# Five x buffers, the forget product in the determinant's buffer, and a new order of every engine's work

## The chip, the cores and the metric

One core of one Trainium2 chip runs the kernel. The metric is the device time of one execution in microseconds; the kernel before takes 7217.87 us (median of 3 runs, 7214.93 to 7221.66).

## The reference, cut to what matters

The input x is 16 images of 128 x 128 positions with 128 channels, that is 64 complex numbers per position. A layer norm gives xn. Three gates are sigmoids or a softplus of xn times a 128x128 matrix. The spectral parts A and B are Fourier sums of 7x7 taps, one complex number per position and channel, and B times x is the input of a recurrence of 16 steps:

```python
Bx_r = Br * x_r - Bi_ * x_i
Bx_i = Br * x_i + Bi_ * x_r
inp_r = delta[..., :c] * input_gate[..., :c] * Bx_r
...
def step(h_state, _):
    h_r, h_i = h_state
    Ah_r = Ar * h_r - Ai * h_i
    Ah_i = Ar * h_i + Ai * h_r
    return ((fg_r * Ah_r + inp_r, fg_i * Ah_i + inp_i), None)
```

The result is added to x, and a second stage (a layer norm, a batch norm and a recurrent sweep over the positions) follows on the sum.

## The kernel before, in words

The first stage goes through the 128 image rows (`ROWS`). One row holds 128 positions on the partitions and 16 images by 128 channels (128x2048 float32); half a row, or one 64-channel part of a whole row, is a tile of 128x1024.

The 16 steps of the recurrence are not run one by one. Each step is a 2x2 matrix with the same trace and determinant every time, so powers of it are polynomials in these two: TR1 (trace, L452), DT1 (determinant, L462), then TR2, DT2, TR4, DT4, the half sums HS1, HS2, HS4, and the coefficients NN, KK, K1 (L739 to L774 and L845 to L881, all on VectorE). TR1 is the sum of the two forget gates (FSUM) times a coefficient. DT1 is their product (FPROD, L493) times a coefficient (L462). Both products run on GpSimd, and so does HS2 minus DT2 (L490) and the two reciprocal roots of the layer norms (L487, L499, 128x16 each). Several sums are made by DMAs that add (`accum_op`), issued by GpSimd: FSUM (L494), TR2 (L467), HS1 (L482), KK (L507), the softplus SP (L503), and the four that add the result to x (L456, L459, L473, L478).

TensorE sums pairs of products through an identity (L283, L303: two products of 128x512, four matmul records each), multiplies for the gates (L315 to L436, four blocks each), turns blocks (L374 to L426) and sums the gram matrix of the second norm (L363, L379). ScalarE normalises (L519, L626, L643, L648, L619, L630), takes the gates out of PSUM (sigmoids, and Relu, Abs, Exp, Ln for the softplus) and squares. VectorE does the products with two inputs: B times x (L743, L759, L838, L842), A times the input (L806, L811, L876, L879), the gate products out of PSUM (L762, L763, L785, L795, L829, L854, L855, L870), the statistics (L792 to L802 of x, L859 to L866 of the sum).

The order on each engine is written out by hand as a list, the same for each row, software-pipelined over four rows: in iteration r one engine works on parts of rows r, r-1, r-2 and r-3. Engines wait for each other by counting semaphores. The loop body holds 12 rows (L191 to L199); the first 12 rows and the last 8 lie outside the loop, so that the loop of 9 passes jumps back 8 times. x lives in four buffers `X[r % 4]`; row r is loaded (L240) once row r-4 has been stored (L248) and normalised (`lnx_ready`, L234). Setup vectors `bias_all` and `w_last` have buffers of their own.

## Time and profile before

| what | before |
|---|---|
| median of 3 runs | 7217.87 us |
| the profiled execution | 7215.73 us |
| its span | 7213.9 us |
| VectorE busy over the span | 6494.4 us (90%) |
| TensorE, ScalarE, GpSimd busy | 6157.3, 5854.8, 3388.2 us |
| mean granted TensorE clock | 0.935 |

The shares are means over two stages. The first one, over the image rows, ends near 5720 us; the second one has no GpSimd work. The timeline of one row and the groups of instructions by line say more than the shares.

### The profile page before, as it was taken

What the parts mean: (1) busy time and instruction counts of PE and PEld (TensorE: products, weight loads), DVE (VectorE), ACT (ScalarE), POOL (GpSimd) and SP (SyncE); (2) the same over time, 40 slices, a digit from 0 to 9 for tenths busy, and PEclk for the clock granted to TensorE, in tenths of its full rate; (3) what the DMA queues carried; (4) which work ended last, traced back from release to release, by engine and by line L of the source; (5) the groups of instructions that cost most, each with busy time, mean ns of one, the idle gap of its engine ahead of it and who ended that gap; (6) DMA issues with size and microseconds to landing.
All of it is one profiled execution on the core that took longest, in us unless ns stands there. A gap on an engine that the chain in (4) does not pass through costs nothing. (4 is left out here: it accounts for less than half of the span.)

```text
span 7213.9 us, 114284 instructions
## 1 busy us (share of the span) xinstructions
PE 6157.3 (85%) x32270; PEld 4453.6 (62%) x32270; DVE 6494.4 (90%) x14183; ACT 5854.8 (81%) x11639; POOL 3388.2 (47%) x1925
## 2 busy tenths in 40 slices
PE   6888888888888888888888888888888689999997
PEld 4555555555555555555555555555555478888886
DVE  7999999999999999999999999999999856666664
ACT  7999989989989989989989889889999555555553
POOL 4666656656556555656656656655666300000000
PEclk9999999999999999999999999999999899999998
DMA  6778778777778777878778777778778568888886
GB/s 131 172 169 172 171 163 172 173 165 168 171 162 173 172 161 172 171 162 172 171 161 172 174 163 171 169 162 172 171 170 172 131 158 201 202 202 202 202 201 136
DMA packets 1067129, 1232.34 MB, mean 171 GB/s; under 512 B 86608, under 2 KB 902736, under 8 KB 1033808
## 3 DMA queue, kind: packets, MB, share of 16 engines
q0 software_dynamic: 165888, 671.16, 49.0%
q1 hardware_dynamic: 900688, 554.81, 29.0%
q8 instruction: 225, 3.69, 0.2%
q14 instruction: 328, 2.69, 0.1%
HBM read 284.13 MB, written 270.53 MB: 77 GB/s over the span
## 5 line engine op out<-in xcount | busy, mean ns | idle before, releaser
L283 PE MATMUL ps_add<-prod_a,ident 128*128 128x512 f32 x2048 | 1277.3, 710 | 874.2 <-DVE prod_b L879 620.9
L283 PE MATMUL ps_add<-prod_b,ident 128*128 128x512 f32 x2048 | 1183.5, 663 | 0.0
L283 PEld LDWEIGHTS ps_add<-prod_a,ident 128*128 128x128 f32 x2048 | 384.4, 220 | 1130.6 <-issue 809.0
L1226 ACT ACTIVATE y_t<-ps_z,vec 128x256 f32<-128x256 f32 x1056 | 500.4, 474 | 455.8 <-PE ps_z L1160 455.8
L283 PEld LDWEIGHTS ps_add<-prod_b,ident 128*128 128x128 f32 x2048 | 447.9, 219 | 607.6 <-issue 607.6
L1303 DVE TENSOR_TENSOR out_half<-x_block,ps_out 128x512 f32<-128x512 f32 x512 | 351.7, 688 | 484.7 <-PE ps_out L1128 477.0
L452 POOL TENSOR_TENSOR trace<-forget_sum,coef 128x1024 f32<-128x1024 f32 x128 | 415.2, 3244 | 457.4 <-DVE k_coef L755 457.4
L1132 PE MATMUL ps_z<-ln_t,ws_t 128*128 128x256 f32 x2112 | 628.0, 379 | 1.4 <-ACT ln_t L1205 1.4
L1160 PE MATMUL ps_z<-y_t,v_t 128*128 128x256 f32 x2104 | 627.5, 380 | 0.0
L1290 DVE TENSOR_SCALAR ln_block<-x_block,norm 128x128 f32<-128x128 f32 x2112 | 578.2, 344 | 13.9 <-DMA x_block<-x_dram 9.8
L487 POOL TENSOR_TENSOR rstd_x<-var,minus_half 128x16 f32<-128x16 f32 x128 | 508.8, 3975 | 76.4 <-DVE var L728 76.2
L619 ACT ACTIVATE ln_x<-x_row,nmr_x,rstd_x 128x128 f32<-128x128 f32 x1024 | 408.0, 481 | 153.4 <-DVE nmr_x L884 153.4
L499 POOL TENSOR_TENSOR rstd_x<-var,minus_half 128x16 f32<-128x16 f32 x128 | 482.5, 3769 | 81.9 <-DVE var L728 81.9
L456 POOL DMA_DIRECT2D x_row<-prod_a x128 | 111.8, 873 | 816.8 <-DVE prod_a L780 802.8
L1132 PEld LDWEIGHTS ps_z<-ln_t,ws_t 128*128 128x128 f32 x2112 | 401.1, 190 | 56.0 <-ACT ln_t L1205 1.9
L1205 ACT ACTIVATE ln_t<-ps_in 128x512 f32<-128x512 f32 x528 | 301.3, 596 | 147.1 <-PE ps_in L1119 139.1
L630 ACT ACTIVATE ln_x<-x_row,nmr_x,rstd_x 128x128 f32<-128x128 f32 x1024 | 406.5, 480 | 0.0
L490 POOL TENSOR_TENSOR half<-half,det 128x1024 f32<-128x1024 f32 x128 | 379.4, 2964 | 39.8 <-ACT half L578 39.8
L462 POOL TENSOR_TENSOR det<-forget_prod,coef 128x1024 f32<-128x1024 f32 x128 | 345.5, 2699 | 0.0
L1160 PEld LDWEIGHTS ps_z<-y_t,v_t 128*128 128x128 f32 x2104 | 335.4, 191 | 11.8
L1119 PE MATMUL ps_in<-ident,ln_block 128*128 128x128 f32 x2112 | 298.4, 275 | 8.8 <-DVE ln_block L1290 8.4
L493 POOL TENSOR_TENSOR forget_prod<-forget 128x1024 f32<-128x1024 f32 x128 | 301.5, 2356 | 7.3 <-ACT forget L587 7.2
(228 smaller groups left out, 18466.7 us busy)
## 6 DMA issues: line engine op xcount, KB each, us to landing
x_block<-x_dram SPq DMA_DIRECT2D x264, 512.0 KB, 5.9
x_row<-in_x_dram SPq DMA_DIRECT2D x256, 512.0 KB, 5.4
soft<-soft_relu POOLq DMA_DIRECT2D x128, 1024.0 KB, 7.1
x_row<-prod_a POOLq DMA_DIRECT2D x256, 512.0 KB, 5.8
x_row<-inp_vec POOLq DMA_DIRECT2D x256, 512.0 KB, 6.1
x_dram<-x_row SPq DMA_DIRECT2D x128, 1024.0 KB, 5.1
out_dram<-out_half SPq DMA_DIRECT2D x1024, 128.0 KB, 3.1
forget_sum<-forget POOLq DMA_DIRECT2D x128, 512.0 KB, 4.6
```

Of the source, the lines that this page charges most:

```text
L283: last = nc.tensor.matmul(psA[bank][:, :, :], ident[:, :], four(t, g), start=t is terms[0], stop=t is terms[-1])
L452: TT(TR1[:, :, :], FSUM[:, :, :], coef[(m - 2) % 2][:, 0, :].unsqueeze(1).broadcast_to([P, NB, H]), ALU.mult).then_inc(trace1_ready, 1)
L487: TT(rstd1[:, :], moment[0][5][:, :], minus_half[:, :], ALU.pow).then_inc(root1_ready, 1)
L490: TT(HS2[:, :, :], HS2[:, :, :], DT2[:, :, :], ALU.subtract).then_inc(e2_ready, 1)
L499: TT(rstd2[:, :], moment[1][5][:, :], minus_half[:, :], ALU.pow).then_inc(root2_ready, 1)
L619: last = nc.scalar.activation(LNX[:, b, 0:C], X[(m - 3) % 4][:, b, :], ACT.Identity, bias=nmr2[:, b:b + 1], scale=rstd2[:, b:b + 1])
L630: last = nc.scalar.activation(LNX[:, b, 0:C], X[(m - 3) % 4][:, b, :], ACT.Identity, bias=nmr2[:, b:b + 1], scale=rstd2[:, b:b + 1])
L1132: nc.tensor.matmul(psZ[g][t % 2][:, 0:HALF], ws_t[:, :], LNT[n_slot % 2][:, chunks(g), t, :], start=True, stop=False)
L1160: nc.tensor.matmul(psZ[g][t % 2][:, 0:HALF], v_t[:, :], rhs, start=False, stop=True).then_inc(z_ready[g], 1)
L1226: nc.scalar.activation(Y[slot % 2][:, chunks(g), t, :], psZ[g][t % 2][:, 0:HALF].rearrange("p (j b) -> p j b", b=NB), ACT.Sigmoid, bias=ve ...
L1290: last = V.tensor_scalar(LN[slot % 2][:, j, :], XT[slot % 4][:, j, :], NORM[slot % 2][:, j:j + 1], NORM[slot % 2][:, TILES + j:TILES + j + ...
L1303: TT(o, XT[slot % 4][:, 4 * g:4 * g + 4, :], psO[g % 2][:, :, :], ALU.add).then_inc(added, 1)
```

## The change

A fifth buffer of x; FPROD is no longer a buffer but is written into DT1 and multiplied there in place; `bias_all` and `w_last` lie in SP and RL, which are not yet used when they are read. The loop body holds 10 rows; the first 10 and the last 8 lie outside it, so that it has 11 passes and jumps back 10 times. The store of the sum is issued one row later. The work of each engine is the same instructions on the same shapes in another order, cut here to GpSimd, VectorE's first and last part, and the places that the prediction speaks of.

```diff
-            X = [sb(f"x_row{i}", [P, NB, C]) for i in range(4)]
+            X = [sb(f"x_row{i}", [P, NB, C]) for i in range(5)]
...
+            FPROD = DT1
...
-            bias_all = sb("bias_all", [P, 3 * C])
-            w_last = sb("gate_w_last", [P, 3 * C])
+            bias_all, w_last = [buf[:, 0:3, :].rearrange("p b c -> p (b c)") for buf in (SP, RL)]
...
-                with eng.Fori(1, ROWS // 12) as i:
-                    for m in range(12):
+                with eng.Fori(1, ROWS // 10) as i:
+                    for m in range(10):
...
-                        if from_row(r, 4):
-                            sp.wait_ge(lnx_ready, 2 * (r - 4) + 2)
-                            sp.sem_inc(sync_step, 1)
-                        if from_row(r, 4):
-                            sp.wait_ge(x1_stored, 16 * (r - 3))
+                        if from_row(r, 5):
+                            sp.wait_ge(x1_stored, 16 * (r - 4))
```

GpSimd's row, of the kernel after (the adds to x of row r-3 and the root of row r stand ahead of this):

```python
if on(r - 1):
    pool.wait_ge(gate_read, 12 * (r - 1) + 6)
    pool.sem_inc(pool_step, 1)
    nc.gpsimd.dma_start(FSUM[:, :, :], FGS[(m - 1) % 2][:, 1, :, :], accum_op=ALU.add).then_inc(forget_summed, 16)
if on(r - 2):
    pool.wait_ge(trace2_half_sq, r - 1)
    TT(HS2[:, :, :], HS2[:, :, :], DT2[:, :, :], ALU.subtract).then_inc(e2_ready, 1)
    pool.wait_ge(level2, 6 * (r - 2) + 4)
    ...
    nc.gpsimd.dma_start(KK[:, :, :], NN[:, :, :], accum_op=ALU.add).then_inc(n2_added, 16)
    nc.gpsimd.dma_start(HS1[:, :, :], DT1[:, :, :], accum_op=ALU.add).then_inc(e1_added, 16)
...
if on(r - 1):
    ...
    nc.gpsimd.dma_start(SP[:, :, :], RL[:, :, :], accum_op=ALU.add).then_inc(soft_added, 16)
    pool.wait_ge(coef_step_1, 6 * (r - 1) + 6)
    pool.wait_ge(forget_summed, 16 * r)
    if from_row(r - 1, 1):
        pool.wait_ge(level1_2, 2 * (r - 2) + 1)
    TT(TR1[:, :, :], FSUM[:, :, :], coef[(m - 1) % 2][:, 0, :].unsqueeze(1).broadcast_to([P, NB, H]), ALU.mult).then_inc(trace1_ready, 1)
    if from_row(r - 1, 1):
        pool.wait_ge(level1_2, 2 * (r - 2) + 2)
    if from_row(r - 1, 1):
        pool.wait_ge(e1_added, 16 * (r - 1))
    TT(FPROD[:, :, :], FGS[(m - 1) % 2][:, 0, :, :], FGS[(m - 1) % 2][:, 1, :, :], ALU.mult).then_inc(forget_prod_ready, 1)
    pool.wait_ge(forget_prod_ready, r)
    TT(DT1[:, :, :], FPROD[:, :, :], coef[(m - 1) % 2][:, 3, :].unsqueeze(1).broadcast_to([P, NB, H]), ALU.mult).then_inc(det1_ready, 1)
    ...
    nc.gpsimd.dma_start(TR2[:, :, :], DT1[:, :, :], accum_op=ALU.add).then_inc(trace2_added, 16)
```

VectorE's row after begins, in this order, with: HS2 = (HS1 - 0.25) HS2; one gate product out of PSUM; eight statistics of x; HS2 = HS2 + 1 - KK; one gate product out of PSUM; eight statistics of x; the 64-wide `mag_inv_mag`; PAS times HS2 (two halves); `inv_mag_eps`; the cross and the straight product of B times x, second half (`b_straight`); `scale`; IG times SP; the moments of x; `coef`; VVS times AC (two halves); two input products out of PSUM; IG times SP; two small coefficient steps; PAS = VVS times A; TR4; a coefficient step; PBuf = VVS times A crossed; an input product out of PSUM; NN; HS4; an input product out of PSUM; `nmr1`. It ends with:

```python
STT(KK[:, :, :], TR2[:, :, :], 0.5, HS4[:, :, :], A, M).then_inc(level2, 1)
...
STT(mag2[:, :], msq[:, 0:H], SPECTRAL_EPS, msq[:, H:2 * H], A, A).then_inc(mag2_ready, 1)
...
STT(KK[:, :, :], KK[:, :, :], 2.0, DT2[:, :, :], M, M).then_inc(level2, 1)
...
last = V.bn_stats(stats2[:, b, :], X[(m - 3) % 5][:, b, :])
...
TT(full(PAS[(m - 2) % 2], 1), full(VVS[(m - 2) % 2], 1), cf2(coef[(m - 2) % 2], 0, True), M)
...
moments(1, stats2, norm2_step, (r - 3), LN2_EPS).then_inc(var2_ready, 1)
...
v.wait_ge(e2_ready, r - 1)
STT(HS4[:, :, :], HS2[:, :, :], -0.25, HS4[:, :, :], A, M).then_inc(level2, 1)
...
TT(full(PAS[(m - 1) % 2], 0), full(XN, 0), cf2(coef[(m - 1) % 2], 4, True), M)
...
TT(full(PBuf, 1), crossed(VVS[(m - 2) % 2], 1), cf2(coef[(m - 2) % 2], 1, False), M).then_inc(a_cross, 1)
...
STT(HS2[:, :, :], HS4[:, :, :], 1.0, NN[:, :, :], A, S).then_inc(level2, 1)
...
STT(K1[:, :, :], TR1[:, :, :], 1.0, HS2[:, :, :], A, M).then_inc(level1_2, 1)
...
STT(inv_mag[:, :], mag_newton[:, :], 1.5, mag_guess[:, :], A, M).then_inc(coef_step_0, 1)
...
TT(pairs(four(PAS[(m - 2) % 2], 0)), pairs(psA[0][:, :, :]), FGS[(m - 2) % 2][:, :, 0:4, :].rearrange("p k b c -> p b k c"), M).then_inc(fah_ready_2, 1)
...
TT(pairs(four(PAS[(m - 2) % 2], 1)), pairs(psA[1][:, :, :]), FGS[(m - 2) % 2][:, :, 4:8, :].rearrange("p k b c -> p b k c"), M).then_inc(fah_ready_2, 1)
...
TT(full(PBuf, 0), crossed(XN, 0), cf2(coef[(m - 1) % 2], 5, False), M).then_inc(b_cross, 1)
...
STT(K1[:, :, :], K1[:, :, :], -1.0, DT1[:, :, :], M, M).then_inc(level1_2, 1)
```

ScalarE normalises the last eight images of row r-1 after `b_straight`, and the first eight of row r after `b_cross`; the sixth of its `gate_read` counts is the forget gate of images 4 to 7. TensorE's row begins with a gate multiplication, and ends with the turns of the last eight images.

## Rows read from the trace of the kernel before

**Rows 1.** Stretch and length; busy PE, PEld, DVE, ACT, POOL; clock, DMA share, GB/s

```profile
1000.00:2000.00 1000.00, 841.47 (x4192) 567.76 (x4193) 981.23 (x2022) 891.76 (x1765) 591.92 (x338) 0.93 0.78 168
```

**Rows 2.** Waits of VectorE from 1000 to 5000 us: total, times, longest

```profile
DVE inp_vec L854 <- PE ps_add L283: 45.5, 8, 6.0
DVE coef L733 <- issue: 18.9, 8, 2.5
```

**Rows 3.** Timeline of VectorE over one row: start, duration, line, tiles

```profile
1999.69 1.20 DVE L806 TENSOR_TENSOR prod_a<-inp_vec,coef 128x1024 f32<-128x1024 f32 x1
...
2007.24 1.22 DVE L838 TENSOR_TENSOR prod_a<-xn,coef 128x1024 f32<-128x1024 f32 x1
2008.37 1.24 DVE L842 TENSOR_TENSOR prod_a<-xn,coef 128x1024 f32<-128x1024 f32 x1
...
2013.14 0.86 DVE L859 BATCH_NORM_STATS2 stats_x<-x_row 128x6 f32<-128x128 f32 x4
2013.92 0.85 DVE L861 BATCH_NORM_STATS2 stats_x<-x_row 128x6 f32<-128x128 f32 x4
...
2027.32 0.22 DVE L752 SCALAR_TENSOR_TENSOR coef<-mag_sq 128x64 f32<-128x64 f32 x1
2027.46 1.22 DVE L755 SCALAR_TENSOR_TENSOR k_coef<-trace,half 128x1024 f32<-128x1024 f32 x1
2028.60 1.22 DVE L759 TENSOR_TENSOR prod_b<-xn,coef 128x1024 f32<-128x1024 f32 x1
2029.73 0.68 DVE L762 TENSOR_TENSOR prod_a<-ps_add,forget 128x512 f32<-128x512 f32 x1
2030.33 0.68 DVE L763 TENSOR_TENSOR prod_a<-ps_add,forget 128x512 f32<-128x512 f32 x1
2030.93 2.18 DVE L766 SCALAR_TENSOR_TENSOR half<-half 128x1024 f32<-128x1024 f32 x1
2033.03 1.21 DVE L767 SCALAR_TENSOR_TENSOR k_coef<-k_coef,det 128x1024 f32<-128x1024 f32 x1
...
2036.57 1.21 DVE L780 TENSOR_TENSOR prod_a<-prod_a,half 128x1024 f32<-128x1024 f32 x1
...
2043.27 1.21 DVE L806 TENSOR_TENSOR prod_a<-inp_vec,coef 128x1024 f32<-128x1024 f32 x1
```

**Rows 4.** Timeline of GpSimd over the same row

```profile
2007.26 3.99 POOL L487 TENSOR_TENSOR rstd_x<-var,minus_half 128x16 f32<-128x16 f32 x1 [0.37 <-DVE var L728]
...
2014.21 2.35 POOL L493 TENSOR_TENSOR forget_prod<-forget 128x1024 f32<-128x1024 f32 x1
2016.51 0.89 POOL L494 DMA_DIRECT2D forget_sum<-forget  x1
...
2028.76 3.27 POOL L452 TENSOR_TENSOR trace<-forget_sum,coef 128x1024 f32<-128x1024 f32 x1 [3.63 <-DVE k_coef L755]
2038.37 0.86 POOL L456 DMA_DIRECT2D x_row<-prod_a  x1 [6.34 <-DVE prod_a L780]
```

**Rows 5.** Timeline of GpSimd in the first rows, VectorE idle beside it

```profile
17.45 2.93 POOL L487 TENSOR_TENSOR rstd_x<-var,minus_half 128x16 f32<-128x16 f32 x1 [16.99 <-DVE var L728]
...
43.02 2.37 POOL L493 TENSOR_TENSOR forget_prod<-forget 128x1024 f32<-128x1024 f32 x1 [7.23 <-ACT forget L587]
```

**Rows 6.** Timeline of TensorE over one row

```profile
2021.20 2.05 PE L283 MATMUL ps_add<-prod_a,ident 128*128 128x512 f32 x2 [5.04 <-DVE prod_b L879]
...
2024.74 1.86 PE L283 MATMUL ps_add<-prod_a,ident 128*128 128x512 f32 x2
...
2036.00 1.02 PE L283 MATMUL ps_add<-prod_a,ident 128*128 128x512 f32 x2
...
2037.72 1.05 PE L393 MATMUL ps_gate<-gate_w,xn_t 128*128 128x128 f32 x8
2038.61 1.06 PE L398 MATMUL ps_gate<-gate_w,xn_t 128*128 128x128 f32 x8
```

**Rows 7.** Timeline of ScalarE: the normalisation of four images

```profile
2038.45 1.64 ACT L519 ACTIVATE xn<-x_row,nmr_x,rstd_x 128x128 f32<-128x128 f32 x4
```

**Rows 8.** Waits of TensorE from 1000 to 5000 us: total, times, longest

```profile
PE ps_turn L311 <- issue: 32.6, 8, 4.5
```

More of the change, by code:

```diff
@@ L76, in metaformer @@
             LNX = sb("ln_x1", [P, NB, C + 2])
-            FSUM, FPROD, TR1, DT1, HS1, DT2, TR2, TR4, HS2, DT4, HS4, NN, K1 = [
-                sb(n, [P, NB, H]) for n in ("forget_sum", "forget_prod", "trace1", "det1", "half1", "det2", "trace2",
+            FSUM, TR1, DT1, HS1, DT2, TR2, TR4, HS2, DT4, HS4, NN, K1 = [
+                sb(n, [P, NB, H]) for n in ("forget_sum", "trace1", "det1", "half1", "det2", "trace2",
                                             "trace4", "half2", "det4", "half4", "n_coef", "k1_coef")]
+            FPROD = DT1
             KK = DT4
@@ L307, in row @@
                 def row(r, m):
+                    if on(r - 1):
+                        bank_free(GATE_READERS, 4, 0, r)
+                        pe.wait_ge(xnt_ready_1, 2 * (r - 1) + 1)
+                        for b in range(4):
+                            last = nc.tensor.matmul(psG[:, 0, b * C:(b + 1) * C], XNT[:, 8 + b, :], wg[:, 0 * C:1 * C], start=True, stop=True)
+                        last.then_inc(gate_sums, 1)
+                    if on(r - 2):
+                        bank_free(ADD_READERS, 2, 0, r)
+                        pe.wait_ge(b_straight, r - 1)
+                        add_up(0, 2, PAS[(m - 2) % 2], PBuf).then_inc(bx_sums_2, 1)
+                    if on(r - 1):
+                        bank_free(GATE_READERS, 4, 1, r)
+                        pe.wait_ge(xnt_ready_1, 2 * (r - 1) + 2)
+                        for b in range(4):
+                            last = nc.tensor.matmul(psG[:, 1, b * C:(b + 1) * C], XNT[:, 12 + b, :], wg[:, 2 * C:3 * C], start=True, stop=True)
+                        last
+                    if on(r - 2):
+                        bank_free(ADD_READERS, 2, 1, r)
+                        add_up(1, 3, PAS[(m - 2) % 2], PBuf).then_inc(bx_sums_2, 1)
                     if on(r):
@@ new lines, in row @@
+                        bank_free(ADD_READERS, 2, 9, r)
+                        add_up(1, 0, PAS[(m - 1) % 2], PBuf).then_inc(bx_sums_1, 1)
+                    if on(r):
+                        bank_free(GATE_READERS, 4, 11, r)
+                        pe.wait_ge(xnt_ready_0, 2 * r + 2)
+                        for b in range(4):
+                            last = nc.tensor.matmul(psG[:, 3, b * C:(b + 1) * C], XNT[:, 4 + b, :], wg[:, 2 * C:3 * C], start=True, stop=True)
+                        last
@@ L516, in row @@
                 def row(r, m):
-                    if on(r - 1):
-                        for b in range(12, 16):
-                            last = nc.scalar.activation(XN[:, b, :], X[(m - 1) % 4][:, b, :], ACT.Identity, bias=nmr1[:, b:b + 1], scale=rstd1[:, b:b + 1])
-                        last.then_inc(xn3, 1)
                     if on(r - 2):
-                        act.wait_ge(trace1_ready, r - 1)
-                        nc.scalar.activation(TR2[:, :, :], TR1[:, :, :], ACT.Square, scale=ROOT_HALF).then_inc(trace1_sq, 1)
@@ L664, in _ @@
+                    if on(r):
+                        act.wait_ge(xn_turned, 4 * r + 2)
+                        nc.scalar.activation(four(XNT, 1)[0:C - 1], psT[0:C - 1, :, :], ACT.Identity).then_inc(xnt_ready_0, 1)
+                    if on(r - 1):
+                        act.wait_ge(det1_ready, r)
+                        nc.scalar.activation(DT2[:, :, :], DT1[:, :, :], ACT.Square).then_inc(det2_ready, 1)
                 rows(act, row)
@@ L730, in row @@
                 def row(r, m):
+                    if on(r - 3):
+                        v.wait_ge(e1_added, 16 * (r - 2))
+                        STT(HS2[:, :, :], HS1[:, :, :], -0.25, HS2[:, :, :], A, M).then_inc(level1_3, 1)
+                        v.wait_ge(ah_sums, 4 * (r - 3) + 3)
+                        TT(pairs(four(PAS[(m - 3) % 2], 3)), pairs(psA[0][:, :, :]), FGS[(m - 3) % 2][:, :, 12:16, :].rearrange("p k b c -> p b k c"), M).then_inc(fah_ready_3, 1)
+                    if on(r):
+                        v.wait_ge(x_loaded, 32 * (r + 1))
+                        for b in range(4, 8):
+                            last = V.bn_stats(stats1[:, b, :], X[m % 5][:, b, :])
+                        for b in range(0, 4):
+                            last = V.bn_stats(stats1[:, b, :], X[m % 5][:, b, :])
@@ new lines, in row @@
+                    if on(r - 3):
+                        v.wait_ge(level1_3, 2 * (r - 3) + 1)
+                        v.wait_ge(n2_added, 16 * (r - 2))
+                        STT(HS2[:, :, :], HS2[:, :, :], 1.0, KK[:, :, :], A, S).then_inc(level1_3, 1)
+                        v.wait_ge(ah_sums, 4 * (r - 3) + 4)
+                        TT(pairs(four(PAS[(m - 3) % 2], 2)), pairs(psA[1][:, :, :]), FGS[(m - 3) % 2][:, :, 8:12, :].rearrange("p k b c -> p b k c"), M).then_inc(fah_ready_3, 1)
+                    if on(r):
+                        for b in range(8, 12):
+                            last = V.bn_stats(stats1[:, b, :], X[m % 5][:, b, :])
+                        for b in range(12, 16):
+                            last = V.bn_stats(stats1[:, b, :], X[m % 5][:, b, :])
+                        last.then_inc(stats1_ready, 1)
```

659 lines of the change are left out of this document (290 added, 369 removed).

## The prediction

> **What bounds the kernel now.** I read the windows of the first stage, then VectorE's waits, then its timeline over one row beside GpSimd's. In a thousand microseconds VectorE is busy for 981; TensorE is busy for 841, ScalarE for 892, GpSimd for 592 [rows 1]. VectorE's waits are almost all of two kinds, eight times each [rows 2]: 2.36 us on nothing the profile shows and 5.69 us on a TensorE addition. Eight is the number of jumps back, so they belong to the jumps, 8.05 us each. The rest is work, one instruction at the heels of the other: from one L806 to the next is 43.58 us [rows 3]. 128 rows of that, with 8 x 8.05 = 64 us of jumps, are the first stage. No wait of VectorE is for a load of x, so the fifth buffer by itself has no time to give back.
>
> One thing in that row is not work. L766 takes 2.18 us; L767 and L780, of the same size, take 1.21 [rows 3]. GpSimd's trace product L452 runs beside it, and the two ends fit: L452 ends at 2032.03 [rows 4], L766 at 2033.11, 1.08 later, about the time of such an instruction alone. L762 and L763, which take one operand from PSUM, passed under L452 at 0.68 as usual. And L452 itself took 3.27 where a product beside an idle VectorE takes 2.37 [rows 5]: it began under L759 and could read only from the moment L759 made way, 2029.73, to 2032.03, which is 2.30 us. I read this as follows: a VectorE instruction with two operands in SBUF and a large GpSimd product exclude each other; whichever holds the operands first finishes, and at the handover the one that has been waiting gets them. So L766 loses 2.18 - 1.21 = 0.97 us per row, and 43.58 - 0.97 = 42.61 us is VectorE's work.
>
> A small GpSimd instruction does not do that. The root L487 (128x16) ran 3.99 us beside L838, L842 and others and 2.93 alone [rows 4, 5]: it lost one VectorE instruction, while L842 took 1.24 instead of 1.22 [rows 3]. The Trainium skill (SBUF — State Buffer, "Who interferes with whom") says that the one of the two that issues first gets the shared ports for the whole instruction and the other is fully blocked. For the large products the trace agrees. Taken to the letter for the roots, it would add some 2.9 us to VectorE's row for each of the two; the row gives 0.03, and the sum goes by the row.
>
> **The change, part by part.** VectorE's instructions stay the same in kind, size and number, so its work stays at 42.61 us. What changes is which of them meet GpSimd's four large products, and every wait. I set out VectorE's new row from zero, with 1.135 us for a 128x1024 (2027.46 to 2028.60 to 2029.73), 0.60 for a PSUM product, 0.775 for four statistics, 0.14 for a 64-wide step [rows 3], and estimates of 0.7 for the moments.
>
> *TR1.* GpSimd may start it when VectorE's K1 = (TR1 + 1) HS2 is done, at 38.7. VectorE goes on with a 64-wide step and two PSUM products, 0.14 + 1.20 = 1.34 us, and then has PBuf = XN crossed (both operands in SBUF). TR1 starts 0.16 us after the point where VectorE can issue its next instruction (L755's next issue at 2028.60, L452 at 2028.76), runs 2.37 [rows 3 to 5], and the waiting instruction gets going about 0.14 before its recorded end (L766 ended 1.08 behind it and takes 1.22). So PBuf waits 0.16 + 2.37 - 0.14 - 1.34 = **1.05 us**. It replaces the 0.97 of L766. Bounds: 0.97 if the two measure alike, 2.30 if GpSimd comes late enough that nothing covers its read. Behind PBuf stand the last K1 of this row and, on the other engines, ScalarE's first eight normalisations, which wait for it.
>
> *The forget product, then DT1.* Sharing DT1's buffer, FPROD must wait for the last K1 (-K1 x DT1), VectorE's last instruction of the row, and for HS1's addition. VectorE's next instruction, HS2 = (HS1 - 0.25) HS2, is under way by then, so FPROD reads from its end: 2.30 - 0.14 = 2.16 us, over a PSUM product and eight statistics, 0.60 + 1.55 = 2.15. Then VectorE's HS2 + 1 - KK goes first, and DT1 reads after it, again 2.16 against 2.15. Cost 0.02 us together, up to 0.25. Behind FPROD on GpSimd's queue wait DT1, the DMA that adds DT1 to TR2, and the next row's four DMAs into x. DT1 ends near 6.7; the TR2 addition goes out near 7.4; x follows at 8.7. The input of ScalarE's TR4 is then there near 13, needed near 18. The sum with x is complete near 23, and its statistics begin at 28. The moved DMAs (FSUM, KK, HS1, SP) are as many as before, 0.9 us of GpSimd each [rows 4], and GpSimd has idle time for them: covered.
>
> *HS2 minus DT2.* It follows FSUM's DMA, which waits for the sixth gate read on ScalarE. Estimate: ScalarE begins the last eight normalisations near 12.3 (`b_straight` at 11.4, and its own backlog since PBuf), two times 1.53 (1.64 less the overlap of a tenth) [rows 7] to 15.4; turns and copies bring TensorE to 16.9; there a turn, five gate groups of 0.89, two additions of 1.72 [rows 6] and the coefficients, 8.9 us, give 25.8; a forget gate on ScalarE gives 26.8. A semaphore and a DMA cost 0.59 (L780's end at 2037.78 to L456 at 2038.37) and 0.89 [rows 3, 4]. So it reads from 28.4 to 30.7. VectorE does sixteen statistics of the sum from 27.9 to 31.0: **nothing lost**, with 0.4 us to spare at the end. If it is late, the product PAS = VVS x A behind the statistics waits, microsecond by microsecond; if it came before 27.0, two products would wait up to 2.2 us.
>
> *Other waits.* TR4 = -2 DT2 + TR4 needs ScalarE's square near 18.8 and is due at 19.6; HS4 needs 22.9 and is due at 23.7: covered by 0.8 us. After PBuf's gate, TensorE is cold (an addition takes 3.54 us, 2021.20 to 2024.74, instead of 1.72 [rows 6]); its sums are wanted only at 1.1 and 4.5 of the next row, and arrive 2 us ahead. SP's loads lose one wait, and its store comes a row later, with nobody waiting for either. The setup buffers and the fifth buffer: nothing, outside the rows.
>
> *The row:* 42.61 + 1.05 + 0.02 = 43.68 us, 0.10 more than before; 127 rows give +13 us.
>
> *Jumps:* ten instead of eight. VectorE's 2.36 stays. TensorE's idle of 4.1 at a jump (32.6 / 8) [rows 8] now falls ahead of a gate group, with some 2 us of cover to the addition that VectorE needs, as before (5.69 was lost there). I take the old 8.05: 10 x 8.05 - 64 = +16 us. Bounds: 10 x 2.36 - 64 = -41 if TensorE's part is covered, +36 at 10 us each, if the late subtraction holds up VectorE too.
>
> *Sum:* 7215.7 (the profiled execution, 1.8 us around its span and 2.1 under the median) + 13 + 16 = 7245. Filling and draining have the same chains, ±8. I say 7246.
>
> **Rivals.**
> 1. *The subtraction of DT2 is late.* By 0.9 us instead of 0.4 in hand, VectorE loses 0.5 us a row: +64 us, 7310. For it: the chain through ScalarE and TensorE is an estimate over 28 us. Against: the margin on the early side is 1.4 us. The early collision would cost 127 x 2.2 = 280 us, 7525.
> 2. *Faster: the product does not hold VectorE.* If L766's second microsecond is its own affair (HS1 has just been written by a DMA), PBuf waits for nothing, and with the new places of the buffers the 0.97 may go: 7246 - 127 x 1.05 = 7113. It decides at PBuf, if its record is 1.2 us beside TR1. Against: L452's 3.27 and the two ends.
> 3. *Faster: the jumps are covered.* If TensorE's idle time at a jump is hidden, 7215.7 + 13 - 41 = 7188. Against: 2 us of cover for 4.1.
> 4. *ScalarE sets the row.* From PBuf it has some 12 us of work to the last eight normalisations and 2 us of slack in the row; each further 0.5 us per row is 64 us, 7310.
> 5. *Nothing:* PBuf's wait equals L766's, and a pass's jump costs less as it comes more often: within 0.2%.
>
> **How the numbers follow.** 0.2% (14.4 us, 7203 to 7232) is about what a measurement of this kernel can tell from no change. My forecast has 0.55; its own range, 7215 to 7290, reaches into the band with 0.17. Rival 1 has 0.15, its early form 0.04, rival 2 0.07, rival 3 0.09, rival 4 0.04, rival 5 0.06. Slower: 0.38 + 0.15 + 0.04 + 0.04 = 0.61. Same: 0.17 + 0.06 = 0.23. Faster: 0.16. The range goes from 7190, near rival 3, to 7335, beyond rivals 1 and 4; the early collision and rival 2 stay out.
>
> **What would show it.** In the profile after, PBuf = XN crossed, first half (`b_cross`), takes 2.2 to 2.3 us and ends 1.08 behind GpSimd's trace product; HS2 = (HS1 - 0.25) HS2 is back at 1.21; the product behind the statistics of the sum is at 1.2; two records of the same line of VectorE are 43.7 us apart; its waits come ten times each. PBuf at 1.2 would make the whole reading wrong; a wait in every row for a TensorE or ScalarE result would make the ladder wrong.

## The result, and the profile after

The kernel after takes 7295.61 us (median of 3 runs, 7294.69 to 7298.98), the kernel before 7217.87; the ratio is 1.0108, 95% interval 1.0086 to 1.0131. I had forecast 7246, so +28 where +78 was measured. The profiled executions differ by 79.9 us of span. Three marks of VectorE say where these lie: the copy of the gram matrix, which ends the first stage, the flag that ends the one sweep of the second, and the end of the span.

| us | before | after | more |
|---|---|---|---|
| gram copy | 5738.30 | 5790.56 | 52.3 |
| from there to the flag | 1431.05 | 1433.08 | 2.0 |
| from the flag's end to the end of the span | 44.4 | 70.0 | 25.6 |
| span | 7213.9 | 7293.8 | 79.9 |

The first two marks, from VectorE's timeline of the kernel after:

```profile
5790.56 0.29 DVE L876 COPY gram<-ps_gram 128x129 f32<-128x129 f32 x1 [9.73 <-PE ps_gram L400]
...
7223.64 0.14 DVE L1330 TENSOR_SCALAR flag<-worst 1x1 int32<-1x1 f32 x1
```

and the same marks of the kernel before:

```profile
5738.30 0.29 DVE L889 COPY gram<-ps_gram 128x129 f32<-128x129 f32 x1 [9.38 <-PE ps_gram L379]
...
7169.35 0.14 DVE L1343 TENSOR_SCALAR flag<-worst 1x1 int32<-1x1 f32 x1
```

**An ordinary row** came out as the ladder of the prediction had it. VectorE's timeline of one row of the kernel after (L865 is PBuf = XN crossed, first half; L723 is HS2 = (HS1 - 0.25) HS2; L820 is KK x 2 DT2; L834 is PAS = VVS x A behind the statistics of the sum):

```profile
1998.05 2.27 DVE L865 TENSOR_TENSOR prod_b<-xn,coef 128x1024 f32<-128x1024 f32 x1
...
2001.51 1.21 DVE L723 SCALAR_TENSOR_TENSOR half<-half 128x1024 f32<-128x1024 f32 x1
...
2004.79 1.25 DVE L735 SCALAR_TENSOR_TENSOR half<-half,det 128x1024 f32<-128x1024 f32 x1
...
2028.44 1.21 DVE L820 SCALAR_TENSOR_TENSOR det<-det 128x1024 f32<-128x1024 f32 x1
...
2032.67 1.20 DVE L834 TENSOR_TENSOR prod_a<-inp_vec,coef 128x1024 f32<-128x1024 f32 x1
...
2041.73 2.27 DVE L865 TENSOR_TENSOR prod_b<-xn,coef 128x1024 f32<-128x1024 f32 x1
```

and GpSimd's beside it (L485 is TR1, L490 the forget product, L492 DT1, L464 FSUM's addition, L467 HS2 - DT2):

```profile
2001.66 3.29 POOL L490 TENSOR_TENSOR det<-forget 128x1024 f32<-128x1024 f32 x1 [2.43 <-DVE k_coef L871]
2005.04 3.23 POOL L492 TENSOR_TENSOR det<-det,coef 128x1024 f32<-128x1024 f32 x1
...
2028.33 0.91 POOL L464 DMA_DIRECT2D forget_sum<-forget  x1 [4.30 <-ACT forget L577]
2028.96 2.92 POOL L467 TENSOR_TENSOR half<-half,det 128x1024 f32<-128x1024 f32 x1
...
2040.56 2.35 POOL L485 TENSOR_TENSOR trace<-forget_sum,coef 128x1024 f32<-128x1024 f32 x1 [1.22 <-DVE k_coef L855]
```

From L865 to L865 is 43.68 us, against 43.58 [rows 3]. L865 ends at 2044.00, 1.09 behind TR1's 2042.91; the instruction that lost its time to TR1 before, L766, is L723 now and back at 1.21; L735 pays 0.03 to the two products.

VectorE's waits of the kernel after, 1000 to 5000 us, to be read against [rows 2], are again those at the jumps alone:

```profile
DVE inp_vec L802 <- PE ps_add L277: 48.3, 9, 5.8
DVE half L723 <- issue: 21.7, 9, 2.5
```

7.8 us a jump, where it was 8.05. TensorE's own idle time there is 47.5 us in 9 against 32.6 in 8 [rows 8]. What is new is hidden in the lengths of records, which no list of waits shows. The groups of VectorE's instructions, shapes kept apart, same stretch (busy us, mean ns of one):

```profile
L865 DVE TENSOR_TENSOR prod_b<-xn,coef 128x1024 f32<-128x1024 f32 x89 | 201.3, 2262 | 0.0
L834 DVE TENSOR_TENSOR prod_a<-inp_vec,coef 128x1024 f32<-128x1024 f32 x89 | 131.1, 1473 | 0.0
L820 DVE SCALAR_TENSOR_TENSOR det<-det 128x1024 f32<-128x1024 f32 x90 | 124.7, 1385 | 0.0
```

L834 and L820 should have a mean near 1210 ns. Over all rows L834 has 29 us too much (16 of them at the ten jumps), L820 16 us, nearly all in five rows of 4.27 to 4.28, each the last row of a pass. One such row, VectorE and then GpSimd:

```profile
2608.83 4.27 DVE L820 SCALAR_TENSOR_TENSOR det<-det 128x1024 f32<-128x1024 f32 x1
```

```profile
2608.69 0.91 POOL L464 DMA_DIRECT2D forget_sum<-forget  x1 [4.26 <-ACT forget L577]
2609.32 2.68 POOL L467 TENSOR_TENSOR half<-half,det 128x1024 f32<-128x1024 f32 x1
```

and one row behind a jump:

```profile
2217.86 2.69 DVE L834 TENSOR_TENSOR prod_a<-inp_vec,coef 128x1024 f32<-128x1024 f32 x1
```

```profile
2216.78 2.68 POOL L467 TENSOR_TENSOR half<-half,det 128x1024 f32<-128x1024 f32 x1
```

In the first, which I call an early collision, HS2 - DT2 came early and L820 ends 1.10 behind its end; in the second it came late and L834 ends 1.09 behind its end. Both follow FSUM's addition, and that follows a gate on ScalarE. Its place wanders. From row to row FSUM's addition comes some 0.35 us later against L820, from -0.15 to +1.47 us, until L834 is held up and the whole pattern falls back. TensorE's additions in two rows that follow each other show why (in each, two pairs, the first behind an idle time of more than 5 us):

```profile
2084.87 2.07 PE L277 MATMUL ps_add<-prod_a,ident 128*128 128x512 f32 x2 [5.68 <-DVE prod_a L861]
2086.74 1.91 PE L277 MATMUL ps_add<-prod_b,ident 128*128 128x512 f32 x2
2088.44 1.46 PE L277 MATMUL ps_add<-prod_a,ident 128*128 128x512 f32 x2
2089.74 1.02 PE L277 MATMUL ps_add<-prod_b,ident 128*128 128x512 f32 x2
...
2128.55 2.08 PE L277 MATMUL ps_add<-prod_a,ident 128*128 128x512 f32 x2 [5.37 <-DVE prod_a L861]
2130.42 1.92 PE L277 MATMUL ps_add<-prod_b,ident 128*128 128x512 f32 x2
2132.13 1.80 PE L277 MATMUL ps_add<-prod_a,ident 128*128 128x512 f32 x2
2133.77 1.02 PE L277 MATMUL ps_add<-prod_b,ident 128*128 128x512 f32 x2
```

The granted clock over these (TensorE's busy time first, the clock after GpSimd's busy time) is 0.50, the lower level of 1.2 GHz, until it rises to 2.4 GHz within the third record. By the trace's record of the clock the rise comes 4.45 us behind the start of the first addition in the first row and 5.14 in the second, 0.69 later. Since TensorE works at half speed until then, the four additions take 0.35 us longer, 6.24 instead of 5.89:

```profile
2084.90:2088.40 3.50, 3.50 (x4) 1.48 (x5) 3.50 (x4) 2.04 (x6) 1.61 (x1) 0.50 1.07 221
2089.80:2092.00 2.20, 2.20 (x16) 1.72 (x15) 2.20 (x10) 1.97 (x4) 2.20 (x1) 1.00 0.01 1
2128.60:2132.10 3.50, 3.50 (x4) 1.46 (x5) 3.50 (x4) 2.03 (x6) 1.60 (x1) 0.50 1.05 216
```

The gram products, the turns, the gates and so FSUM's addition stand behind these four.

Behind the flag no engine computes in either kernel. What moves there are the last outputs, for a few microseconds, and the queue that loads code: 37 packets of it after, 21 before. This is that queue's line of the DMA view, from the flag to the end, after and then before:

```profile
q14 instruction: 37, 0.30, 1.8%
```

```profile
q14 instruction: 21, 0.17, 1.3%
```

The program goes through its sweep loop in 8 outer passes of 4 inner ones; this input needs one sweep, so 3 inner and 7 outer passes find the flag down and jump over the whole sweep.

The branch at the head of the outer loop shows which engine is late. These are its eight records on VectorE and on SyncE, after and then before (shortest, median and longest in ns, then the start of the first and of the last):

```profile
L968 DVEq COMPARE_BRANCH  x8: 50/56/63, 7232.1 to 7293.4; - x8
L968 SPq COMPARE_BRANCH  x8: 40/45/45, 7238.4 to 7247.1; - x8
```

```profile
L981 DVEq COMPARE_BRANCH  x8: 50/56/63, 7178.0 to 7187.4; - x8
L981 SPq COMPARE_BRANCH  x8: 40/45/53, 7202.1 to 7213.6; - x8
```

In the kernel after VectorE needs 61.3 us for its seven empty outer passes, mostly 9.4 to 9.7 each, where SyncE needs 8.7 in all and TensorE and ScalarE no more than 10. In the kernel before VectorE needs 9.4 in all, and SyncE is the late one: it comes to its first record here 32.6 us behind the flag (14.6 after), since its three empty inner passes take some 8 us each (6 us for all three after). So in each kernel one engine is late, and not the same one.

My theory was then: **A**, 25.6 us are empty passes fetching code; **B**, the first stage's 52.3 us are the wandering subtraction; **B2**, it wanders with TensorE's clock; **C**, a jump costs what its waits and the late subtraction show, 9.7 us; **D**, the fifth buffer is what lets the order stand.

### The profile page after: what moved, and what is told of

Read it like the earlier page. It is cut to its first block and busy times, and to the rows that moved or that the text cites. A ratio compares the mean times of both kernels' runs of the same rounds, so it can differ in the third digit from the quotient of the medians.

```text
span 7293.8 us, 115105 instructions
## 1 busy us (share of the span) xinstructions
PE 6178.5 (85%) x32270; PEld 4426.7 (61%) x32270; DVE 6544.7 (90%) x14183; ACT 5830.2 (80%) x11641; POOL 3463.6 (47%) x1925
## 5 line engine op out<-in xcount | busy, mean ns | idle before, releaser
L277 PE MATMUL ps_add<-prod_a,ident 128*128 128x512 f32 x2048 | 1254.1, 698 | 705.5 <-DVE prod_a L861 699.8
L460 POOL TENSOR_TENSOR rstd_x<-var,minus_half 128x16 f32<-128x16 f32 x128 | 581.7, 4544 | 30.6 <-DVE var L718 16.4
L490 POOL TENSOR_TENSOR det<-forget 128x1024 f32<-128x1024 f32 x128 | 409.9, 3202 | 309.8 <-DVE k_coef L871 309.8
L476 POOL TENSOR_TENSOR rstd_x<-var,minus_half 128x16 f32<-128x16 f32 x128 | 481.4, 3761 | 82.0 <-DVE var L718 81.4
L464 POOL DMA_DIRECT2D forget_sum<-forget x128 | 117.1, 915 | 646.7 <-ACT forget L577 634.9
L492 POOL TENSOR_TENSOR det<-det,coef 128x1024 f32<-128x1024 f32 x128 | 413.0, 3227 | 10.0
L450 POOL DMA_DIRECT2D x_row<-inp_vec x128 | 109.8, 857 | 636.4 <-DVE inp_vec L775 452.9
L485 POOL TENSOR_TENSOR trace<-forget_sum,coef 128x1024 f32<-128x1024 f32 x128 | 300.4, 2347 | 156.0 <-DVE k_coef L855 156.0
L618 ACT ACTIVATE xn<-x_row,nmr_x,rstd_x 128x128 f32<-128x128 f32 x512 | 210.9, 482 | 187.9 <-DVE prod_b L865 187.9
L467 POOL TENSOR_TENSOR half<-half,det 128x1024 f32<-128x1024 f32 x128 | 348.3, 2721 | 0.0
```

Source lines behind the costliest of these rows:

```text
L277: last = nc.tensor.matmul(psA[bank][:, :, :], ident[:, :], four(t, g), start=t is terms[0], stop=t is terms[-1])
L460: TT(rstd1[:, :], moment[0][5][:, :], minus_half[:, :], ALU.pow).then_inc(root1_ready, 1)
L476: TT(rstd2[:, :], moment[1][5][:, :], minus_half[:, :], ALU.pow).then_inc(root2_ready, 1)
L490: TT(FPROD[:, :, :], FGS[(m - 1) % 2][:, 0, :, :], FGS[(m - 1) % 2][:, 1, :, :], ALU.mult).then_inc(forget_prod_ready, 1)
L492: TT(DT1[:, :, :], FPROD[:, :, :], coef[(m - 1) % 2][:, 3, :].unsqueeze(1).broadcast_to([P, NB, H]), ALU.mult).then_inc(det1_ready, 1)
```

## The experiments

All ratios are to the kernel before, with 95% intervals; the kernel before measured 7213.23 to 7214.46 us beside them.

**1. The second stage's code in other places.**

```diff
                 rows(act, row)
+                for _ in range(214):
+                    act.wait_ge(setup, SETUP_STEPS)
```

(and so on the other engines)

> The kernel after, with waits that are already met put behind each engine's last row (49 instructions more on SyncE, 16 on TensorE, 55 on GpSimd, 53 on ScalarE, 10 on VectorE), so that the code of the second stage lies at the same places, modulo 128 instructions, as in the kernel before. Nothing else differs. Theory A, the 25.6 us between the two kernels behind VectorE's last record are the empty passes of the sweep loop fetching code, and how many fetches a pass needs hangs on where the code lies: the time from VectorE's last record to the end of the span goes from 70.0 to about 44 us, the gram copy stays near 5790.6, and the kernel takes about 7270 us. Rival, that stretch is output still on its way, or something of the first stage's state: it stays near 70 us and the kernel near 7296.

Measured: 7243.04 us, 1.0038 (1.0024 to 1.0053). From the flag to the end are 24.3 us, with this many packets of code:

```profile
q14 instruction: 6, 0.05, 0.6%
```

The gram copy came at 5782.4; three rows collided early in this run instead of five. Two of these waits make one instruction: the trace has 99 records more on SyncE, 112 on GpSimd, 108 on ScalarE and 20 on VectorE (TensorE's waits are not in it), about twice what the expectation counts. So 20 to 112 instructions on an engine, which nothing waits for, take 46 us from the stretch: it is code loading, and it hangs on where code lies. VectorE's empty passes take 1.4 us each here. The expected 44 us did not come, but this does not refute the places modulo 128, for SyncE, the late engine of the kernel before, did not get its place: with the row loop's body counted once, the trace has 562 records of it ahead of the second stage in the kernel before, 451 in the kernel after and 550 here. VectorE, with 2928 records, lies 384, three times 128, short of the 3312 of the kernel before, and is as quick as there.

**2. The same places exactly.**

```diff
-                for _ in range(214):
+                for _ in range(726):
                     act.wait_ge(setup, SETUP_STEPS)
```

(against run 1; likewise on TensorE and VectorE, while SyncE and GpSimd keep the padding of run 1)

> The kernel after with more met waits behind each engine's last row, so that each engine's code of the second stage lies at the very places of the kernel before, not only modulo 128 instructions (which gave a stretch of 24.3 us with 6 fetches where before has 44.4 us with 21). Theory, the fetches hang on the absolute place in an engine's own code: 44 us and some 21 fetches behind VectorE's last record. Rival, they hang on something else too (where the engines' codes lie in memory, or the first stage's length): another number, 15 to 70 us. The padding itself may cost up to 25 us ahead of the second stage.

Measured: 7286.53 us, 1.0100 (1.0080 to 1.0121), with the padding's own cost in it, since VectorE's part stands ahead of the gram copy (5819.1, 28.5 us later) and the rest cost 11 us up to the flag. From the flag to the end: 22.7 us, 6 packets, where the theory wanted 44. But SyncE is at 550 records here too, 12 short of its place in the kernel before; VectorE is at 3312, as there, and takes 1.3 us a pass, as there. So this run does not refute the theory of the place in an engine's own code either. Run 9 bears on it again.

**3. No empty outer passes.**

```diff
-            SWEEPS = CHUNKS
+            SWEEPS = 4
```

> The kernel after with the sweep loop's outer count 1 instead of 8, so at most 4 sweeps instead of 32; this input needs one, so seven empty passes are left out and no sweep. Theory A: the stretch behind VectorE's last record is those passes, about 9.4 us each, and shrinks from 70 us to 5 to 25; the kernel takes 7230 to 7250 us. Rival, the stretch is the end of the program or output on its way: 7296.

Measured: 7237.04 us, 1.0035 (1.0023 to 1.0046); flag at 7220.21, end at 7235.1, so 14.8 us and 6 packets instead of 70.0 and 37. Theory A holds for the stretch: seven empty passes were 55 us. The gram copy came at 5787.2. The seven runs lie between 7228.82 and 7255.81; why they spread so is open.

**4. The subtraction tied down.**

```diff
-                    if on(r - 1):
-                        pool.wait_ge(gate_read, 12 * (r - 1) + 6)
-                        pool.sem_inc(pool_step, 1)
-                        nc.gpsimd.dma_start(FSUM[:, :, :], FGS[(m - 1) % 2][:, 1, :, :], accum_op=ALU.add).then_inc(forget_summed, 16)
                     if on(r - 2):
                         pool.wait_ge(trace2_half_sq, r - 1)
+                        if on(r):
+                            pool.wait_ge(mag2_ready, r + 1)
                         TT(HS2[:, :, :], HS2[:, :, :], DT2[:, :, :], ALU.subtract).then_inc(e2_ready, 1)
+                    if on(r - 1):
+                        pool.wait_ge(gate_read, 12 * (r - 1) + 6)
+                        pool.sem_inc(pool_step, 1)
+                        nc.gpsimd.dma_start(FSUM[:, :, :], FGS[(m - 1) % 2][:, 1, :, :], accum_op=ALU.add).then_inc(forget_summed, 16)
```

> The kernel after, with GpSimd's HS2 - DT2 ahead of FSUM's addition and tied to VectorE's mag2, the instruction ahead of KK x 2 DT2, so that it no longer follows the sixth gate read. Theory B, the late subtraction costs 29 us at PAS = VVS x A and the early one 16 us at KK x 2 DT2: both lines come to 1.21 us in every row, rows without a jump take 43.6 to 43.7 us, and the kernel takes about 7250 us (7245 to 7260). FSUM's addition is then issued up to 3.5 us later; should TR1 come late for it, PBuf = XN crossed grows beyond 2.3 us and eats the gain. Rival, those two lines are held by something else (a DMA, ScalarE): they keep their long records and the time stays near 7296.

Measured: 7242.43 us, 1.0038 (1.0024 to 1.0052). The groups of VectorE's instructions (L837 is L834 of the kernel after, L823 its L820, L868 its L865):

```profile
L868 DVE TENSOR_TENSOR prod_b<-xn,coef 128x1024 f32<-128x1024 f32 x90 | 203.7, 2264 | 0.0
...
L837 DVE TENSOR_TENSOR prod_a<-inp_vec,coef 128x1024 f32<-128x1024 f32 x91 | 109.8, 1206 | 0.0
L823 DVE SCALAR_TENSOR_TENSOR det<-det 128x1024 f32<-128x1024 f32 x90 | 109.5, 1217 | 0.0
```

Both lines are at their own time in all rows but one (L837 has one record of 3.38), PBuf is unchanged, rows without a jump take 43.60 to 43.70 us, and a jump lengthens the rows around it by 7.25 us, not 9.7 (VectorE's wait for nothing shown falls there from 2.4 to 0.3 us). The gram copy comes at 5737.2, 53.4 us earlier, and 1.1 ahead of the kernel before. So theory B holds: with the subtraction tied down the whole excess of the first stage is gone. What is left are 0.06 us a row, 8 us, and the jumps, ten at 7.25 instead of eight at 8.9 by the same measure, 2 us; so the rest of the stage must have given back some 11. The first and the last rows show 6 of them, and four single rows of the kernel before, longer without a jump, 3. The stretch behind the flag stays: 69.2 us.

**5. TensorE kept at the high clock.**

```diff
+                        if on(r):
+                            bank_free(TURN_READERS, 1, 1, r)
+                            for _ in range(6):
+                                nc.tensor.matmul(psT[:, :, :].rearrange("p a b -> p (a b)")[:, 0:3 * C], ident[:, :], wg[:, :], start=True, stop=True)
```

> The kernel after with six more matmuls per row (identity by the gate weights, 128x384, into the turn bank, read by nobody) where TensorE stands idle for 5.4 us ahead of the additions that PBuf = VVS x A crossed releases. Theory B2, the subtraction's drift of 0.35 us a row comes from those additions running at the low clock for a while: here all four take 1.02 us, the drift is gone, the sixth gate read and so FSUM's addition and HS2 - DT2 come about 2 us earlier than KK x 2 DT2 in every row, and KK x 2 DT2 waits about 3.06 us for it in every row: 127 x 3 = some 380 us more, about 7650 us (7500 to 7750). A TensorE that is faster makes the kernel slower. Rival, the drift has another source: within 30 us of 7296.

Measured: 7338.52 us (two runs, 7327.05 and 7349.99), 1.0176 (1.0156 to 1.0196). Slower, as expected, by 43 us over the kernel after and not by 380. TensorE's additions in a row of it, behind the added matmuls (L369):

```profile
2005.33 4.03 PE L369 MATMUL ps_turn<-gate_w,ident 128*128 128x384 f32 x12
2011.35 1.12 PE L277 MATMUL ps_add<-prod_a,ident 128*128 128x512 f32 x2 [1.99 <-DVE prod_a L865]
2012.31 1.02 PE L277 MATMUL ps_add<-prod_b,ident 128*128 128x512 f32 x2
2013.17 1.02 PE L277 MATMUL ps_add<-prod_a,ident 128*128 128x512 f32 x2
```

The drift is gone: FSUM's addition now lies within -0.16 and +0.3 us of KK x 2 DT2 in 90 of 110 rows (29 in the kernel after), and is back near 1.47 only right behind a collision. So B2 holds for the drift. My number missed: the gate read did not come 2 us earlier, it stops at the place that it reached in the kernel's best rows, for a reason that I did not look for. That is the edge of a collision: the instructions of FSUM's addition that collided were issued 0.13 to 0.16 us ahead of KK x 2 DT2, and others issued up to 0.14 ahead did not collide. Twenty-one rows collide instead of five.

**6. Both edits together,** the diffs of runs 4 and 5.

> Both edits: the six matmuls and HS2 - DT2 tied to mag2 ahead of FSUM's addition. Theory B and B2: with the subtraction tied down nothing hangs on the earlier gate read, KK x 2 DT2 and PAS = VVS x A stay at 1.21 us, and the kernel takes what it took with the subtraction first, 7242 us, or up to 20 us less at the jumps (7220 to 7245). Rival, the matmuls cost time themselves (TensorE late elsewhere, or a lower clock): the loss of the kernel with the matmuls alone stays here as well.

Measured: 7242.02 us, 1.0041 (1.0027 to 1.0056): what the subtraction alone gave, at a mean clock of 0.967 instead of 0.931. The matmuls cost nothing by themselves, and the higher clock gives nothing.

**7. A short trace product.**

```diff
-TT(TR1[:, :, :], FSUM[:, :, :], coef[(m - 1) % 2][:, 0, :].unsqueeze(1).broadcast_to([P, NB, H]), ALU.mult)
+TT(TR1[:, 0:1, :], FSUM[:, 0:1, :], coef[(m - 1) % 2][:, 0, :].unsqueeze(1).broadcast_to([P, 1, H]), ALU.mult)
...
+                V.memset(TR1[:, :, :], 0.5)
```

> The kernel after with GpSimd's trace product TR1 made for the first image alone (128x64); the other 15 images keep a constant 0.5 written once at the start, so the states and the output are others. Lock theory (the prediction's): PBuf = XN crossed waits for the end of TR1, so its record goes from 2.26 to 1.21 us in every row, a row without a jump from 43.67 to about 42.6 us, and the kernel from 7296 to about 7160 us (127 x 1.05 less). Rival 2 of the prediction, the second microsecond of that record is VectorE's own affair: it stays at 2.26 and the time near 7296.

Measured: 7238.54 us, 1.0036 (1.0020 to 1.0051). PBuf (L866) and PAS = VVS x A (L835):

```profile
L835 DVE TENSOR_TENSOR prod_a<-inp_vec,coef 128x1024 f32<-128x1024 f32 x91 | 151.0, 1660 | 0.0
...
L866 DVE TENSOR_TENSOR prod_b<-xn,coef 128x1024 f32<-128x1024 f32 x90 | 108.6, 1207 | 0.0
```

The record is at 1.21 in every row: it was TR1 that held it, and rival 2 falls. The time fell by 57 us only, not by 133: with a shorter row the subtraction comes later against VectorE, and L835 pays 0.45 us a row, where L834 had paid 0.26. And a wait comes up that the kernel after lacks, in 55 of some 91 rows (1000 to 5000 us), for ScalarE's square of TR2:

```profile
DVE trace L795 <- ACT trace L534: 25.4, 55, 0.6
```

With a similar wait for TensorE (6.1 us) that is another 0.35 us a row.

**8. The same with the subtraction tied down,** the diffs of runs 4 and 7.

> The kernel after with TR1 made for the first image alone (the other 15 images a constant 0.5, so another output) and with HS2 - DT2 tied to mag2 ahead of FSUM's addition. Where TR1 alone was cut, PBuf = XN crossed came to 1.21 us but PAS = VVS x A took back 54 us, since the subtraction came later by as much as the row got shorter. Theory: with the subtraction tied down the 1.05 us are free in every row: rows of 42.6 us, and about 127 x 1.05 = 133 us under the kernel with the subtraction first, 7110 us (7100 to 7140). Rival, something else sets the row then (ScalarE, or the chain through FSUM): 43.2 us or more a row, 7190 us or more.

Measured: 7157.12 us, 0.9921 (0.9901 to 0.9941), 85 us under run 4 and not 133. Rows without a jump take 42.5 to 43.7 us, 42.99 in the mean. VectorE's waits from 1000 to 5000 us have two lines that the kernel after lacks:

```profile
DVE trace L798 <- ACT trace L537: 22.2, 46, 0.6
...
DVE inp_vec L787 <- PE ps_add L277: 5.0, 15, 0.4
```

So without the lock half of the rows wait for ScalarE's square of TR2: the rival of this run, in part. The product's hold on VectorE is worth 0.65 us a row here, and ScalarE takes most of the rest.

**9. Four x buffers.**

```diff
+                        if from_row(r, 4):
+                            sp.wait_ge(lnx_ready, 2 * (r - 4) + 2)
+                            sp.sem_inc(sync_step, 1)
-                        if from_row(r, 5):
-                            sp.wait_ge(x1_stored, 16 * (r - 4))
+                        if from_row(r, 4):
+                            sp.wait_ge(x1_stored, 16 * (r - 3))
```

(and `X` with four buffers, 12 rows in the loop and the store one row earlier)

> The kernel after with four x buffers as before: the load of row r waits for the second half of row r-4's normalisation (lnx_ready) and for its store, which goes out one row earlier again; 12 rows in the loop, since four does not divide ten. Theory D, the fifth buffer gives no time by itself but is what lets this order stand: here ScalarE ends that normalisation some 11 us behind PBuf = XN crossed, the load lands about 6.5 us later, and VectorE's first statistics of x, due 3 us behind PBuf, wait some 15 us in every row: a row of about 59 us, some 9200 us in all (8800 to 9500). Rival, the loads are hidden with four buffers too: 7280 to 7300.

Measured: 8976.1 us, 1.2447 (1.2422 to 1.2472), rows of 58 us. VectorE's waits, same stretch:

```profile
DVE stats_x L732 <- DMA x_row<-in_x_dram: 926.7, 68, 14.6
```

13.6 us a row for the load, where the expectation of this run had 15. Theory D holds. Behind the flag this run takes 44.6 us with 21 packets, nearly as the kernel before: SyncE is at 562 records ahead of the second stage again, and is late again in its inner passes, while VectorE, at 3330, is quick.

**10. No jumps.**

```diff
-                for r in range(1 * 10):
-                    row(r, r % 10)
-                with eng.Fori(1, ROWS // 10) as i:
-                    for m in range(10):
-                        row(10 * i + m, m)
-                for r in range(ROWS // 10 * 10, ROWS + LAST_DEPTH):
+                for r in range(ROWS + LAST_DEPTH):
                     row(r, r % 10)
```

> The kernel after with the rows written out one after the other, without a loop: no jump back. Theory C, each of the ten jumps costs 9.7 us, because the engines fetch the loop's head from memory then, and straight code is fetched ahead: VectorE's waits at HS2 = (HS1 - 0.25) HS2 for nothing shown and at the input product for TensorE are gone, and the kernel takes some 97 us less, 7198 us, give or take 26 for the places of the second stage's code. Rival, code must be fetched at the same rate anyway, and straight code stalls as often in other places: 7280 us or more.

Measured: 7204.35 us (ten runs, 7183.94 to 7221.54), 0.9988 (0.9978 to 0.9997). VectorE has no wait of either kind left, and the gram copy comes at 5709.3, 81 us earlier. Another 10 us are behind the flag (60.1 us instead of 70.0, with ScalarE as the late engine, 8.0 us a pass), and not in the rows. Of the 97 us the rest went into more early collisions (nine at 3.05 us instead of five; nothing resets the drift now) and into PBuf, whose mean is 2358 ns instead of 2262, 12 us over the rows: GpSimd starts TR1 0.19 us behind the end of K1 instead of 0.09, and I do not know why. Theory C holds. That a jump is a fetch of code fits the code queue: in the kernel after it moves 8 packets in each row with a jump of the loop and at most 3 in the loop's other rows, and without the loop at most 4 in any row. Why these runs spread by 38 us is open.

**11 and 12. Both plans mended.** The kernel after with the edits of runs 4 and 10, the kernel before with that of run 10 alone, and in both the 32 possible sweeps as five nested loops of two, so that 5 passes stay empty instead of 10.

```diff
+                def nest(left, base):
+                    with eng.Fori(0, 2) as i:
+                        more = eng.value_load(flag[0:1, 0:1], min_val=0, max_val=1)
+                        with eng.If(more == 1):
+                            k = i if base is None else base * 2 + i
+                            if left > 1:
+                                nest(left - 1, k)
+                            else:
+                                sweep(k)
+                                eng.wait_ge(flag_set, k + 2)
+                                eng.sem_inc(verdict_seen, 1)
+                nest(5, None)
```

> The kernel after with three edits: HS2 - DT2 tied to mag2 ahead of FSUM's addition, no loop over the rows, and the 32 possible sweeps as five nested loops of two, so that 5 passes stay empty instead of 10. From 7242 with the subtraction first: 10 jumps at 7.25 us less (-72), 0.1 us a row more at PBuf as in the run without jumps (+13), the stretch behind VectorE's last record from 69 to about 22 us (-47): 7136 us (7115 to 7165). Rival, straight code costs its own stalls and the nest as many fetches as the two loops: 7190 or more.

> The kernel before with the last two of these edits: no loop over the rows (8 jumps at 8.9 us, -71) and the five nested loops of two (from 44 to about 22 us, -22): 7214 - 93 = 7121 us (7100 to 7150), the same as the mended kernel after within 30 us, since the two plans' rows differ by 0.07 us only. Rival, the fifth buffer's plan is better by itself once its waits are mended: the kernel after mended is faster by 30 us or more.

Measured: 7125.18 us, 0.9879 (0.9862 to 0.9895), for the kernel after mended; 7113.99 us, 0.9859 (0.9843 to 0.9876), for the kernel before mended. Both beat both kernels. Their intervals overlap, but the four times of each do not (7124.65 to 7129.83 and 7109.48 to 7114.61): the plan of before is 11 us faster. From the flag to the end are 17.9 and 17.8 us. Rows take 43.73 us in the plan of after and 43.59 in that of before, which PBuf accounts for, at 2.36 where the instruction that waits for TR1 in the plan of before takes 2.18. So the new plan shows no gain that the old one lacks; the gains lie in the jumps and the empty passes.

## Why the prediction was right, and where it was not

- *VectorE sets the pace, and GpSimd's product excludes its two-operand instructions:* right. L766's second microsecond moved to PBuf as said, 2.26 us, 1.09 behind TR1, and goes when TR1 goes (run 7). The Trainium skill (SBUF — State Buffer, "Who interferes with whom") says that a VectorE instruction with two inputs in SBUF contends with a GpSimd instruction that reads SBUF; run 7, 2262 against 1207 ns, agrees. The finer rule, that whoever holds the operands first finishes, did not hold in the early collisions (next but one).
- *The forget product and DT1 at 0.02 us, the ordinary row at 43.68:* right, 0.03 and 43.68.
- *"Nothing lost" at HS2 - DT2, with 0.4 us to spare late and 1.4 early:* this step failed. The mean place was good (it was to read from 28.4, though the terms add up to 28.3; it starts 27.4 to 29.0 us behind the row's start), but it is not one place. The chain to it runs through additions at the low clock, and drifts by 0.35 us a row over 1.6 us, wider than I allowed on the late side. On the early side I had put the edge at 27.0, since I let the instruction that comes first go first; in fact the collisions came at 27.4, where VectorE's KK x 2 DT2 had been issued 0.49 us ahead of the product and still waited for its end. Rival 1 gave it 64 us late or 280 early; in fact both forms come in one kernel and cost 53 (run 4). I had priced the early form at 2.2 us; it is 3.05.
- *Jumps, ten at 8.05:* the waits were right, 7.8 us, but waits are not the whole of a jump. The rows around one were 8.9 us longer in the kernel before and 9.7 after, so ten cost 26 us more than eight, and not 16. 1.6 of the 9.7 are the late subtraction, the case for which I had named 10 us each, and I took the other value.
- *Filling and draining, ±8, "the same chains":* this term missed the 25.6 us behind the flag, since I looked at chains of work alone. Behind the last record lay 44.4 us that the span shows and no group does, some 22 of them code loading, going by run 2's 22.7, and they became 70.0, of which VectorE's empty passes are 55 (runs 1 to 3). Within the stage the first and the last rows gave back 6 (run 4).
- *Waits for TR4, HS4 and PBuf's gate covered:* right, none is in the list of waits. *The fifth buffer gives nothing by itself:* not shown, as no run has the old order with five buffers; the new order cannot do without it, and takes 1680 us more with four (run 9).
- *Rivals:* 2 fell by run 7, 3 by the 5.4 us that L802 still waits at a jump; 4 came up only where the lock was gone (runs 7 and 8); 5 by the 78 us.

So the direction came from one part of the working, 0.1 us a row and two jumps, that proved to be worth nothing net (run 4 is level with before at the gram copy), and the 78 us measured came from two others, the subtraction and the code behind the flag. That the time moved the way I said was luck to that extent, and 7296 lies outside the forecast's own range, which ended at 7290, and inside the whole one only because that was stretched for rivals 1 and 4.

## What to carry to other kernels

Where an engine's instruction has a slot of its length between two others that exclude it, its time must be tied to the engine that it must not meet, and not to a third engine's result: a chain with a clock in it can drift, here by 0.35 us a row. Look at the mean length of each record by shape, since what GpSimd's products took from VectorE stood in no list of waits. And read the span's end: the loop that went on empty behind the last result cost 55 us here, and the branch records say on which engine.

## What the runs showed that I had not expected

- Seven empty passes of a loop of nothing but a test and a far jump took 55 us, on one engine of four, and padding of 20 to 112 instructions an engine changed 70.0 us into 24.3. The Trainium skill (Runtime: NRT & Kernel Launch, "Instruction fetch mechanics") says that a taken branch whose target isn't in the window of pages held forces a DMA fetch before execution goes on, and that sequential code streams on its own; runs 3 and 10 agree (37 packets to 6; no waits left in straight code). In run 1 the seven passes stayed, and the whole stretch needed 6 packets, as many as in run 3 without them. What sets the number is not settled, but in the runs with the row loop each engine goes with its own count of records ahead of the second stage, the loop's body counted once: VectorE was late at 2908 and 2909 (the kernel after and runs 4 to 8) and quick at 2928, 3312 and 3330; SyncE was late at 562 (the kernel before and run 9) and quick at 451 and 550. No run moved one engine alone.
- A jump of the row loop cost TensorE 47.5 / 9 = 5.3 us of idle time and VectorE 2.4 us (0.3 in run 4).
- TensorE stood at 1.2 GHz for the first additions after an idle time of mostly 5 to 6 us in 110 of 111 rows, and the moment of the rise moved against the row by some 0.7 us a row, which made the additions 0.35 us longer each time. A filled gap ended that, and the kernel got slower by it.
- In an early collision VectorE's instruction was issued 0.14 us behind the start of GpSimd's DMA instruction and 0.49 ahead of the product that followed, and still ended 1.10 behind that product: it did not get in between the two. Whether the DMA instruction holds what VectorE needs, no run separates.
